# First chunk of W split around the adapter gathers, packing split, constants moved behind it

### Which function is being tuned?

```
Bx  = einsum('bni,bri->bnr', x, cond_B[ids])       # adapter of each batch entry
y   = einsum('bnr,bor->bno', Bx, cond_A[ids])
base = einsum('bnd,od->bno', y, W_base) + b_base
route = top2_softmax(einsum('bnd,ed->bne', y, W_gate))   # normalised over the two
h   = einsum('bnd,erd->bner', y, A) * route[..., None]
out = x + base + einsum('bner,eor->bno', h, B)
```

### Which lines change?

SP issues only the first piece (a quarter, 256 KB) of W's first chunk ahead of its gathers, with a semaphore of its own, and the other three pieces behind them. VectorE packs its first quarter of the adapters as a piece of one chunk of 128 rows and a piece of three; TensorE starts the first product when the first piece of W and the first packed piece are there, and waits for the others before the second. ACT executes one small Copy ahead of its constants, and issues the six constants besides `ident` after its packing, in another order. There are seven pairs of dummy matmuls instead of six.

```diff
-WARM_UP = 6
+WARM_UP = 7
+        warm_act = sb("warm_act", [P, 1])
+        w_first = sem("w_first")
-        def pack_a(s, copy):
-            part = slice(s * QC, (s + 1) * QC)
+        def pack_a(first, end, copy):
+            part = slice(first, end)
             return copy(a_sb[:, part, :, :], a_raw[:, :, part, :].rearrange("p b c r -> p c b r"))
 # SP
-            load_w(0, 0)
+            sp.dma_start(w_ring[:, 0, 0:1, :], WT[0, 0, :, 0:1, :]).then_inc(w_first, 16)
             sp.wait_ge(ids_loaded, 16)
             for b in SP_GATHERS:
                 gather_a(sp, b, a_loaded)
+            sp.dma_start(w_ring[:, 0, 1:QC, :], WT[0, 0, :, 1:QC, :]).then_inc(w_loaded[0], 16)
             for s in range(1, QUARTERS):
                 load_w(0, s)
 # ACT
             for b in ACT_GATHERS:
                 gather_a(act, b, a_loaded)
+            act.wait_ge(warm_ready, 1)
+            act.activation(warm_act[:, :], z_sb[:, 0, 0, 0:1], ACT.Copy)
             act.dma_start(ident_sb[:, :], ident).then_inc(ident_loaded, 16)
-            (bias, fold, fold, block8, rank_desc, spread: six dma_starts)
             act.wait_ge(a_loaded, 16 * (BATCH - len(POOL_GATHERS)))
             act.wait_ge(a_pooled, 16 * len(POOL_GATHERS))
             for s in (1, 3):
-                pack_a(s, lambda o, i: act.activation(o, i, ACT.Copy)).then_inc(a_act, 1)
+                pack_a(s * QC, (s + 1) * QC, lambda o, i: act.activation(o, i, ACT.Copy)).then_inc(a_act, 1)
+            (spread, block8, rank_desc, fold, fold, bias: the same six)
 # DVE
-            for s in (0, 2):
-                pack_a(s, dve.tensor_copy).then_inc(a_dve, 1)
+            pack_a(0, 1, dve.tensor_copy).then_inc(a_dve, 1)
+            pack_a(1, QC, dve.tensor_copy).then_inc(a_dve, 1)
+            pack_a(2 * QC, 3 * QC, dve.tensor_copy).then_inc(a_dve, 1)
 # TensorE, multiply_w
+                first = q == 0 and s == 0
+                if first:
+                    pe.wait_ge(w_first, 16)
+                    pe.wait_ge(a_dve, 1)
+                else:
+                    pe.wait_ge(w_loaded[s], 16 * (q + 1))
+                    if q == 0 and s % 2:
+                        pe.wait_ge(a_act, s // 2 + 1)
+                    elif q == 0:
+                        pe.wait_ge(a_dve, 3)
                 for i in range(QC):
                     c = s * QC + i
+                    if first and i == 1:
+                        pe.wait_ge(w_loaded[0], 16)
+                        pe.wait_ge(a_dve, 2)
```

More of the change, by code:

```diff
@@ L335, in _ @@
             for s in (1, 3):
-                pack_a(s, lambda o, i: act.activation(o, i, ACT.Copy)).then_inc(a_act, 1)
+                pack_a(s * QC, (s + 1) * QC, lambda o, i: act.activation(o, i, ACT.Copy)).then_inc(a_act, 1)
+            act.dma_start(lg_sb[:, 0:RANK], spread).then_inc(consts_loaded, 16)
+            act.dma_start(block8_sb, block8).then_inc(consts_loaded, 16)
+            act.dma_start(desc_raw, rank_desc).then_inc(consts_loaded, 16)
+            act.dma_start(fold_raw[0:PARTS * QUAD, :, :], fold).then_inc(consts_loaded, 16)
+            act.dma_start(fold_raw[PARTS * QUAD:P, :, :], fold[0:QUAD]).then_inc(consts_loaded, 16)
+            act.dma_start(bias_sb[:, :], bias).then_inc(consts_loaded, 16)
             def copy_g(q):
@@ L517, in multiply_w @@
                     pe.wait_ge(g_ready, q - 1)
-                pe.wait_ge(w_loaded[s], 16 * (q + 1))
-                if q == 0:
-                    pe.wait_ge(a_act if s % 2 else a_dve, s // 2 + 1)
+                first = q == 0 and s == 0
[8 more added lines that the diff above has]
+                        pe.wait_ge(a_dve, 3)
                 for i in range(QC):
                     c = s * QC + i
+                    if first and i == 1:
+                        pe.wait_ge(w_loaded[0], 16)
+                        pe.wait_ge(a_dve, 2)
                     mm = pe.matmul(g_ps[q % 2][:, :], a_sb[:, c, :, :].rearrange("p b r -> p (b r)"), w_ring[:, s, i, :], start=(c == 0), stop=(c == CH - 1))
```

### Where does the old version spend its time?

How to read it: one execution, slowest core, us unless ns; L and a number is a source line. 1 busy time by engine, 2 the same in 40 slices (tenths; PEclk the granted TensorE clock), 3 DMA queues, 4 the chain that set the end, 5 groups by cost and what they waited for, 6 DMA issues and landing times.

```text
span 248.8 us, 2901 instructions
## 1 busy us (share of the span) xinstructions
PE 238.7 (96%) x1117; PEld 103.3 (42%) x1117; DVE 121.5 (49%) x249; ACT 32.2 (13%) x63; POOL 7.5 (3%) x21
## 2 busy tenths in 40 slices
PE   7599999999999999999999999999999999799993
PEld 3244565433543344244343443443344254244440
DVE  0100101000328073358467197299099489459983
ACT  0300000421010220030030310400120000010000
POOL 2000200000000000000000000000000000000000
PEclk9989999999999999999999999999999999999998
DMA  5999999999999976854999979999999999976876
GB/s 206 360 415 414 419 421 421 417 421 420 415 421 421 423 275 194 306 182 159 328 426 427 424 312 294 415 374 277 421 408 378 316 412 392 427 309 265 356 311 253
DMA packets 16111, 88.56 MB, mean 356 GB/s; under 512 B 2210, under 2 KB 4386, under 8 KB 6626
## 3 DMA queue, kind: packets, MB, share of 16 engines
q1 hardware_dynamic: 14690, 87.50, 89.6%
q10 hardware_dynamic: 1312, 0.62, 0.9%
q0 software_dynamic: 96, 0.26, 0.3%
HBM read 54.82 MB, written 33.55 MB: 355 GB/s over the span
## 4 chain that ended last, share of the span: by engine, by line
PE 84%; DMA 11%; DVE 2%; SPq 1%; issue 1%; DVEq 0%
PE out_ps L582 28%; PE g_ps L523 22%; PE g_ps L582 11%; PE bx_ps L551 10%; DMA out<-x_sb 5%; DMA x_sb<-xT 3%; PE out_ps L537 3%; PE out_ps L532 3%; PE tok_ps L559 3%; DMA m_sb<-A 2%; PE tok_ps L597 1%; PE bx_ps L565 1%; PE tok_ps L606 1%; SPq L196 1%; DMA ids_sb<-ids 0%
## 5 line engine op out<-in xcount | busy, mean ns | idle before, releaser
L582 PE MATMUL out_ps<-zt_sb,m_sb 128*128 128x512 f32 x180 | 82.6, 595 | 0.0
L485 DVE SCALAR_TENSOR_TENSOR x_sb<-out_ps,bias_sb,x_sb 128x512 f32<-128x512 f32 x90 | 64.9, 748 | 27.8 <-PE out_ps L582 23.7
L523 PE MATMUL g_ps<-m_sb,a_sb 128*128 128x512 f32 x128 | 59.1, 612 | 2.6 <-DVE a_sb L202 2.6
L582 PEld LDWEIGHTS out_ps<-zt_sb,m_sb 128*128 128x128 f32 x180 | 33.6, 190 | 41.7 <-issue 38.2
L523 PEld LDWEIGHTS g_ps<-m_sb,a_sb 128*128 128x128 f32 x128 | 24.0, 195 | 32.4 <-issue 32.4
L582 PE MATMUL g_ps<-zt_sb,m_sb 128*128 128x512 f32 x76 | 36.6, 598 | 0.0
L551 PE MATMUL bx_ps<-x_sb,b_sb 128*32 128x512 f32 x256 | 29.1, 595 | 1.6 <-DMA x_sb<-xT 1.6
L457 DVE TENSOR_REDUCE top<-tok_ps 128x4 f32<-128x32 f32 x8 | 1.5, 192 | 56.1 <-PE tok_ps L559 56.0
L485 DVE SCALAR_TENSOR_TENSOR x_sb<-g_ps,bias_sb,x_sb 128x512 f32<-128x512 f32 x38 | 27.5, 747 | 2.4 <-PE g_ps L582 0.8
L582 PEld LDWEIGHTS g_ps<-zt_sb,m_sb 128*128 128x128 f32 x76 | 13.9, 190 | 15.6 <-issue 13.6
L346 ACT ACTIVATE m_sb<-out_ps 128x512 f32<-128x512 f32 x28 | 14.5, 604 | 31.0 <-PE out_ps L537 31.0
(11 more groups left out here) (56 smaller groups left out, 70.2 us busy)
## 6 DMA issues: line engine op xcount, KB each, us to landing
x_sb<-xT SPq DMA_DIRECT2D x32, 1024.0 KB, 9.0
out<-x_sb SPq DMA_DIRECT2D x24, 1024.0 KB, 9.5
m_sb<-WT SPq DMA_DIRECT2D x16, 1024.0 KB, 11.8
out<-x_sb SPq DMA_DIRECT2D x15, 512.0 KB, 2.9
m_sb<-EgT SPq DMA_DIRECT2D x1, 1088.0 KB, 14.2
be_sb<-BeT SPq DMA_DIRECT2D x1, 1024.0 KB, 9.5
b_raw<-B SPq DMA_DIRECT2D x8, 128.0 KB, 4.7
out<-x_sb SPq DMA_DIRECT2D x2, 256.0 KB, 2.9
```

Of the source, the lines that this page charges most:

```text
L485: dve.scalar_tensor_tensor(out=x, in0=out_bank[OUT_BANK[n]][:, :], scalar=bias_sb[:, c:c + 1], in1=x, op0=ALU.add, op1=ALU.add).then_inc(o ...
L523: mm = pe.matmul(g_ps[q % 2][:, :], a_sb[:, c, :, :].rearrange("p b r -> p (b r)"), w_ring[:, s, i, :], start=(c == 0), stop=(c == CH - 1))
L582: pe.matmul(out_bank[OUT_BANK[n]][:, :], m_sb[:, b // STRIPS, c // QC, b % STRIPS, (c % QC) * P:(c % QC + 1) * P], zt_sb[:, b % Z_SLOTS, : ...
```

### How fast was the old version?

| what | value |
|---|---|
| time, median of 3 (lowest to highest) | 249.93 us (249.24 to 252.88) |
| the profiled execution | 250.5 us, span 248.8 us |
| TensorE (PE) busy | 238.7 us, 96% of the span |
| PE's waits for others: first tile zeroed / adapters packed / x | 1.6 / 2.6 / 1.6 us |
| VectorE (DVE), ScalarE (ACT) busy | 121.5 us, 32.2 us |
| mean DMA rate | 356 GB/s, 88.56 MB |

### What was expected?

The prediction took TensorE, busy 96% of the span, as the bound. 2.0 us of earlier start plus about 1.7 us of clock, less 0.5 us, gave about 3.2 us: 246.6 us, range 245.0 to 249.0.

### What happened to the run time?

The kernel now needs 1.3% more time.

| what | before | changed |
|---|---|---|
| time, median (lowest to highest) | 249.59 us (247.11 to 252.88), 4 runs | 252.2 us (250.5 to 253.83), 4 runs |
| ratio, changed to before | | 1.0129, 95% interval 1.0065 to 1.0192 |
| the profiled execution, its span | 250.5, 248.8 us | 253.83, 252.1 us |
| PE's waits: adapters / W / x | 2.6 / - / 1.6 us | - / 2.5 / 3.5 us |
| VectorE, ScalarE busy | 121.5, 32.2 us | 121.2, 32.3 us |

The change made the kernel about 1.3% slower. Ratios leave out executions in a slow state and medians are over all of them, so the two need not agree.

A forecast was written before the change was run, and what follows sets the result against it.

The forecast's parts named there:

- The gathers land earlier and TensorE starts near 9.1 us: Kernel start: last gather lands at 8 to 9 us, not 10.52; first real matmul about 9.1, not 11.09, gaining 2.0 us.
- The rest of chunk 0 lands at 9.5 to 10 us and costs a few tenths: Kernel start: W's other three pieces, issued behind the gathers, land last, perhaps at 9.5 to 10 us, costing a few tenths.
- The next quarter's first chunk has 2.9 us of slack: W's next chunk, issued at 16.49 us, lands at 23.9 and is needed near 26.8, leaving 2.9 us of slack.
- 1.7 us of clock come back: From 11 to 17 us the granted clock was 0.72; running mostly at full clock regains about 1.7 us.
- About 3.2 us in all: Whole kernel: gains of 3.7 us less 0.5 of costs, about 3.2 us, a little over 1% faster.
- the forecast's 2.0 us of start: Kernel start: the part of the gain from TensorE beginning real work at about 9.1 us instead of 11.09.
- The wait for x near the end grows past the gain: Strongest other way, near the end: earlier stores collide with loads, and x's wait outgrows the gain; about 251.5 us, no separate chance.
- Stores started earlier: Within the strongest other way: stores begun earlier collide with the loads, lengthening the wait for x near the end.

### Why was the prediction wrong?

It forecast 246.6 us, about 1% faster; the kernel became 1.3% slower, and 252.2 us lies outside the range.

**The main cause** is the split of W's first chunk, which holds all of W back and takes what the rest of the change gives. With only 256 KB of W ahead of the eight gathers of 128 KB, the DMA engines were half idle: from 2 to 6 us they moved 152 GB/s instead of 299. By 14 us 0.80 MB were missing, 1.9 us of a full queue, and the next quarter of W came 2.7 us later. So the early start was lost again: the first quarter of W was multiplied, and the next product began, at 30.2 us (30.0 before the change). In two further profiles with the split and the rest of the change it was 29.4 and 30.3 us, and in two with W's first chunk whole again 28.6 and 28.0.

In time, with the split alone undone the changed kernel went from a ratio of 1.0116 (1.0034 to 1.0198) to 1.0026 (0.997 to 1.0082) on the same chip, 2.4 us between the medians (252.81 and 250.38). The intervals overlap, so this alone is weak. With the last wait for `x` cut into quarters, so that it hardly counts, undoing the split beside the rest of the change (packing in pieces, a seventh dummy pair, ACT's early Copy, late constants) took the ratio from 1.0017 (0.9975 to 1.006) to 0.9888 (0.9821 to 0.9955), and the median from 248.61 to 247.03 us. Those two were measured on different chips, each beside the kernel before. An estimate from four kernels with the last wait cut, which compares within each chip (both halves against neither, the rest against the split), gives the split's cost as 1.3 us and the rest's gain as 2.1, if the two simply add up.

The split explains why nothing was gained. That the kernel became slower than before needs a second thing, the last wait for `x`: all of the profiled 3.3 us arise there, and with that wait cut into quarters in both kernels the change is no longer behind (248.61 against 249.38 us). Why that wait grew stays open.

Step by step:

- *The gathers land earlier and TensorE starts near 9.1 us.* Mostly right: packing began at 9.43 us instead of 10.52 and the first product at 9.80 instead of 11.09, 1.3 us earlier rather than 2.0. In other executions of the same start packing began between 8.9 and 10.7 us.
- *The rest of chunk 0 lands at 9.5 to 10 us and costs a few tenths.* This step failed. It landed at 13.4 us, and TensorE waited 2.5 us. The forecast gave no working for its figure, and the kernel before had a row that spoke against it: a 1 MB chunk issued at 5.64 us, behind the gathers, took 7.5 us to land. The 768 KB issued at 5.63 us took 7.8. By 13.4 us the engines had moved 3.12 MB, of which W's first chunk and the gathers are 2.10, so some 1 MB of what was issued behind had gone through beside them.
- *The next quarter's first chunk has 2.9 us of slack.* This failed too. The prediction left the landing at 23.9 us where it was and allowed a few tenths; it put the bytes that are not moved at the start, 0.80 MB or 1.9 us, at nothing. The chunk landed at 26.6 us, and TensorE went on with it at 26.7. Eight passes of 3.7 us in all were left to do, so the next product could not begin before 30.4 us by the chain of waits, where it was 30.2 before the change: that alone took away the whole gain of the start in this execution.
- *1.7 us of clock come back.* Right in the profiled execution, where the granted clock from 11 to 17 us went from 0.72 to 1.00; but the kernel before does not always lose them. In one of its executions with only the last wait altered, the first 40 passes took 17.4 us instead of 19.1, and the next product began at 28.45 us, 1.8 us ahead of the changed kernel, which W holds to 30.2. With the last wait altered, the mean granted clock of an execution was 0.992 or 0.993 in 11 of 12 before the change, and 0.998 or more in 10 of 12 after it. 0.7% of 249 us would be that 1.7 us, though a mean does not say where the clock fell.
- *About 3.2 us in all.* With the last wait cut, the rest of the change gave an estimated 2.1 us, and the split took some 1.3 of them. The 2.1 us seem to be mostly the clock. With W's first chunk whole, packing began at 10.4 and 11.0 us, hardly earlier than before (10.52), and the next product at 28.0 and 28.6 us, about where the kernel before had it (28.45) in the execution in which its clock stayed up. So in these runs the earlier gathers came with the split alone, and the split is what holds W back: of the forecast's 2.0 us of start nothing was to be had.
- *The wait for x near the end grows past the gain* was named as the way to a slower time, with 251.5 us. That is where the profiled loss appears: the wait went from 1.6 to 3.5 us, and the clock fell behind it, so that 3.64 us of products took 5.16. The price was near, but not for the reasons given: the clock did not fall at the first wait for W (1.00 from 11 to 17 us), and that earlier stores caused the later load is not shown. With that wait taken quarter by quarter the changed kernel fell from 252.81 to 248.61 us.

What stays open is why the last load of `x` came later in both profiles of the changed kernel (216.8 and 216.0 us, against 215.0 before). Between the first of these and the kernel before, the DMA issues stand within 0.4 us of each other from 95 to 195 us, and at 195 us within 0.1; from 201 us on they are 1.1 us apart. From 195 to 215 us the engines moved 7.3 and 7.6 MB in those two executions, 7.9 MB in the kernel before, but also 7.9 MB in the changed kernel with the last wait altered. So the slower rate is not a fixed consequence of the change; no run separated a tendency from the scatter. Stores started earlier, which the prediction named as the reason, are not needed for it: in the first profile the store ahead of that load left at 194.9 us, as before (195.0). In the second it left 1.0 us earlier and the load still landed 1.0 us later. With W's first chunk whole it left 1.5 us earlier, and the load landed 1.1 us earlier.

### What carries over to other kernels?

Before a large transfer is moved behind small ones, ask whether the small ones alone keep the DMA engines full: here the bytes not moved in a half idle stretch, ahead of a saturated one, came back as a delay of everything behind. What a transfer costs at its new place in the queue is best read from one that already stands there. A gain at the start of a kernel is worth only what the last wait leaves of it: the rest of this change showed (ratio 0.9888) where the last wait had been cut into the pieces that the products need, and not (1.0026) where it had not. A term read from one profile, such as a clock that fell once, has to be weighed by the share of executions in which it occurs.

### What did the runs show of the hardware?

- The clock after a gap is not set by the gap's length alone. Behind 2.60 us without matmuls in the kernel before the granted clock was 0.72 from 11 to 17 us, a mix of the 2.4 and the 1.2 GHz level. With W's split alone it fell behind 2.32 us (0.76). Behind 1.91 us in another execution, and behind 2.54 and 3.11 us in two of the changed start, it stayed at 1.00 in that stretch. The same twelve dummy matmul passes, from the same 1.6 us on, took 6.87, 7.68 and 8.24 us in three executions, with their first weight loads about 0.85 us apart and the later ones 0.43. The Trainium skill, in "TensorE: Matmul & The Clock Gate", section "What's actually happening", says that one kernel has different numbers of slow matmuls at its start in different runs; these rows, of one start in three kernels, agree.
- Gathers from three queues did not stand in for one large transfer: from 2 to 6 us the engines moved 152 to 165 GB/s in the four profiles with 256 KB of W ahead of them, and 298 to 304 GB/s in the four with 1 MB ahead. The Trainium skill, in "DMA: Bandwidth & Descriptors", section "Issuing engines are not separate DMA queues", says that all queues run on the same 16 engines and that more issuers save issue time only; the rows fit it.
- The stretch from 205 to 210 us moved 383 GB/s in the kernel before and 308 in the changed one, at DMA shares of 0.99 and 0.97; the engines were as busy and carried a fifth less. The issues had been within 0.1 us of each other at 195 us and were 1.1 us apart from 201 us on, so the two stretches do not hold quite the same transfers.
